# Two attention blocks on eight cores: the causal weights' loads change queue, the first keys are cut first, TensorE gets idle matmuls, and the whole order is written anew

## The chip, the cores and the metric

One Trainium2 chip; the program runs on its 8 cores, and each core takes 4 of the 32 sequences from start to end, with no exchange between cores. Every core reads the same weights. The time is the device time of one launch in microseconds (us), that of the slowest core.

## What is computed

A residual stream `x` of 32 sequences of 512 tokens with 256 features goes through four steps, all behind a layer norm:

```python
x = x + mqa(layernorm(x))          # layer 0: 16 heads of 16, one shared key and value head, full softmax
x = x + fp8_ffn(layernorm(x))      # layer 0: 256x256, x and weight rounded to float8 e4m3, bf16 result
x = x + causal(layernorm(x))       # layer 1: 16 heads of 16, ALiBi bias, causal mask
x = x + lora_ffn(layernorm(x))     # layer 1: W + up_aux @ (lora_up @ (lora_down @ down_aux)), bias
```

Matrix products in float32 are done with operands cut into two parts (upper and lower) of the type fp32r; three products of parts stand for one.

## The kernel before

A sequence is one step `c` of 4 per layer. Scores are worked out twice: a `max` tile (one head, 128 queries by 512 keys) goes to PSUM `ps_max`, and VectorE reduces it to the row maximum; an `exp` tile (keys by queries) goes to PSUM `ps_rest`, and ScalarE takes its exponential into `probs`; `pv` multiplies with the values into the single bank `ps_pv`. A sequence of layer 0 has 64 `max`, 64 `exp` and 16 `pv` steps, one of layer 1 has 64, 40 and 12. `ps_max` has 3 banks, `ps_rest` 4. The maxima enter the `exp` tiles as two more rows of the operand `q_op`: `split` (VectorE) makes two parts, `m` (TensorE) transposes them, `load_m` (a DMA) puts them in place. Heads 0 to 7 lie in partitions 0 to 63 of the operands and heads 8 to 15 in 64 to 127, so a `max` and an `exp` tile of different halves of the heads use different rows of the TensorE array.

`ORDER` is a list of steps written out by hand; every step may have a part on several engines, and each engine runs its parts in the order of the list, waiting on semaphores. `name` is layer 0, `name+` layer 1; `2*a|b` is a, b, a, b. So what stands ahead of a step on its own engine (DMA issues on SP's queue too) must be done or issued first, and positions of steps on different engines say nothing of each other. `ON_VECTOR` lists the cuts and norms that VectorE does in place of GpSimd (POOL).

At the start the order matters most. SP issues the first sequence's load and all of layer 0's constants; then `raw+`, ten DMAs: eight for the raw weights of layer 1 (four small LoRA matrices and `w_qk`, `w_v`, `w_o`, `w_f`, into the unused `probs`) and two that copy ALiBi rows; then `load_x` of the second sequence. VectorE does in its order: `norm1` of the first sequence, the first `weights`, the lower parts of xT and q, `stat1` of the second sequence (two of four), the other `weights`, `split_kv` (the cut of the first keys and values), `stat1` (the other two), the sum and cut of layer 1's feed-forward weight (`lora+`, `cut_whole_f`, which needs TensorE's `lora+`), and then the first `max`. TensorE does `xt`, `qk`, `kv`, `qk`, `v`, `lora+` (which waits for all eight raw loads), and then the first `max`. POOL clears both halves of `q_op`, takes the inverse deviation for `norm1`, and later cuts the other raw weights (`cut+`). `max` number 0 needs its queries (`load_q`) and its keys (`load_k`, three DMAs behind `split_kv`).

At the end the last sequence has only a chain: `pv`, `otr`, `ont`, `out`, `norm2`, `ft`, `ffn`, `store`, in two halves.

## Time and profile before

| what | us |
|---|---|
| median of 3 timed runs | 546.87 (546.73, 546.87, 568.49) |
| the profiled execution, its own time | 544.32 |
| its slowest core (core 3), first to last instruction | 542.1 |
| spans of cores 0 to 7 | 535.8, 535.2, 536.6, 542.1, 538.7, 528.2, 530.0, 535.5 |
| mean granted TensorE clock of cores 0 to 7 | 0.952, 0.949, 0.945, 0.940, 0.946, 0.961, 0.957, 0.952 |
| busy on core 3: TensorE, VectorE, ScalarE, POOL | 492.3, 404.5, 305.1, 224.1 |

The time counts what lies around the span of the slowest core too: 544.32 beside 542.1. One of the three timed runs, 568.49, was disturbed and isn't used. The granted clock is a share of 2.4 GHz; 0.50 is 1.2 GHz. PE is TensorE's matmuls and PEld its weight loads, DVE is VectorE, ACT is ScalarE, SPq the DMA queue of SP.

### The profile page before, as it was taken

To read this page: it belongs to the slowest core of one execution; us is meant where nothing else is said; L and a number is where in the kernel's file an instruction comes from. 1 tells how busy PE (TensorE), PEld (TensorE's weight loads), DVE (VectorE), ACT (ScalarE), POOL (GpSimd) and SP (SyncE) were. 2 spreads that over 40 slices of the span, in tenths; PEclk is the share of its full clock that TensorE was granted. 3 is DMA by queue.
4 is the path that set the end of the run, shared out by engine and by line. 5 is a ranking of instruction groups with operands and counts; after the bars stand their busy time and mean duration, and the time that the engine had idled before them with its cause. 6 is when DMAs were issued, how large, how long until landed. Compare 5 with 4: busy or idle time off the path is not lost.

```text
span 542.1 us, 10242 instructions; the slowest of 8 cores (528.2 to 542.1 us)
## 1 busy us (share of the span) xinstructions
PE 492.3 (91%) x3424; PEld 279.6 (52%) x3424; DVE 404.5 (75%) x1129; ACT 305.1 (56%) x576; POOL 224.1 (41%) x265
## 2 busy tenths in 40 slices
PE   0568999999999999999999979999999999999974
PEld 0324434345544453445644754656755676566664
DVE  5169679779789889897668877786787768886253
ACT  1201286787478866986685515675555565574620
POOL 7049311225582718474582453531627121502403
PEclk9955699899999999999999977999999999999997
DMA  4803660314130163236899784356913157401111
GB/s 117 208 15 59 241 112 3 61 41 60 56 60 3 42 113 50 50 131 115 109 117 160 95 98 59 128 125 75 119 42 48 26 85 117 48 2 42 42 39 39
DMA packets 29963, 42.69 MB, mean 79 GB/s; under 512 B 3990, under 2 KB 18604, under 8 KB 29644
## 3 DMA queue, kind: packets, MB, share of 16 engines
q1 hardware_dynamic: 29656, 41.78, 42.7%
q8 instruction: 27, 0.44, 0.4%
q10 hardware_dynamic: 256, 0.26, 0.3%
q14 instruction: 24, 0.20, 0.2%
HBM read 15.03 MB, written 6.95 MB: 41 GB/s over the span
## 4 chain that ended last, share of the span: by engine, by line
PE 69%; DVE 15%; issue 4%; POOL 4%; SPq 3%; DMA 2%; ACT 2%; ACTq 0%; DVEq 0%; POOLq 0%
PE ps_pv L475 9%; PE ps_rest L1277 8%; PE ps_pv L1299 7%; PE ps_max L442 7%; DVE maxima L800 6%; PE ps_rest L455 6%; PE ps_rest L1309 6%; PE ps_max L1249 6%; PE ps_rest L1340 3%; PE ps_rest L510 2%; DMA xin<-in_x 2%; PE ps_rest L531 2%; SPq L1117 2%; PE ps_rest L1271 2%; PE ps_rest L1325 1%
## 5 line engine op out<-in xcount | busy, mean ns | idle before, releaser
L800 DVE TENSOR_REDUCE maxima<-ps_max 128x1 f32<-128x512 f32 x256 | 160.5, 681 | 29.0 <-PE ps_max L442 28.5
L576 ACT ACTIVATE probs<-ps_rest 128x512 f32<-128x512 f32 x256 | 136.1, 600 | 33.7 <-PE ps_rest L455 32.7
L1617 DVE CUSTOM_DVE_ANT_0 ps_max<-ps_max,mask 128x512 f32<-128x512 f32 (+3 forms) x256 | 120.7, 513 | 34.9 <-PE ps_max L1249 33.0
L442 PE MATMUL ps_max<-k_op,q_op 62*128 62x512 f32 x256 | 106.0, 490 | 9.2 <-DVE maxima L800 4.0
L1398 ACT ACTIVATE probs<-ps_rest 128x512 f32<-128x512 f32 x160 | 87.1, 604 | 47.6 <-PE ps_rest L1277 43.8
L455 PE MATMUL ps_rest<-q_op,k_op 64*128 64x512 f32 x256 | 94.5, 450 | 0.0
L1249 PE MATMUL ps_max<-k_heads,q_op 62*128 62x512 f32 (+3 forms) x256 | 80.3, 383 | 6.2 <-DVE maxima L1617 5.3
L1277 PE MATMUL ps_rest<-q_op,k_heads 64*128 64x512 f32 (+3 forms) x256 | 75.4, 375 | 0.0
L442 PEld LDWEIGHTS ps_max<-k_op,q_op 62*128 62x128 f32 x256 | 46.3, 199 | 48.6 <-DVE maxima L800 33.6
L475 PE MATMUL ps_pv<-probs,v_op 128*32 128x512 f32 x512 | 68.2, 610 | 0.0
L455 PEld LDWEIGHTS ps_rest<-q_op,k_op 64*128 64x128 f32 x256 | 42.2, 186 | 37.1 <-ACT probs L576 17.8
L1249 PEld LDWEIGHTS ps_max<-k_heads,q_op 62*128 62x128 f32 x256 | 42.2, 187 | 36.9 <-DVE maxima L1617 25.0
L1277 PEld LDWEIGHTS ps_rest<-q_op,k_heads 64*128 64x128 f32 x256 | 41.4, 191 | 0.0
L1617 DVE DVE_READ_ACCUMULATOR2_ANT maxima<- 128x1 f32 x256 | 35.9, 140 | 0.0
L1556 POOL TENSOR_SCALAR qparts<-qf 128x512 fp32r<-128x512 f32 x13 | 8.1, 626 | 55.5 <-issue 32.0
L673 POOL TENSOR_SCALAR neg_mean<-meanvar 128x4 f32<-128x4 f32 x8 | 1.6, 197 | 63.4 <-DVE meanvar L832 46.7
L1271 PE MATMUL ps_rest<-identb,maskb 64*128 64x128 bf16 x192 | 27.6, 225 | 0.0
L1340 PE MATMUL ps_rest<-xT,w_qk 128*128 128x512 f32 x96 | 25.7, 406 | 0.0
L1527 POOL TENSOR_SCALAR neg_mean<-meanvar 128x2 f32<-128x2 f32 (+1 forms) x12 | 2.3, 192 | 53.0 <-DVE meanvar L1657 53.0
L1299 PE MATMUL ps_pv<-probs,v_first 128*32 128x512 f32 (+3 forms) x256 | 23.5, 469 | 0.0
L1299 PE MATMUL ps_pv<-probs,v_op 128*32 128x512 f32 (+3 forms) x256 | 22.9, 462 | 0.5 <-ACT oT L1409 0.5
L475 PEld LDWEIGHTS ps_pv<-probs,v_op 128*32 128x32 f32 x512 | 10.9, 108 | 18.5 <-issue 13.2
(176 smaller groups left out, 772.5 us busy)
## 6 DMA issues: line engine op xcount, KB each, us to landing
q_op<-qparts SPq DMA_DIRECT2D x48, 128.0 KB, 4.6
q_op<-qparts SPq DMA_DIRECT2D x24, 256.0 KB, 6.5
k_heads<-qparts SPq DMA_DIRECT2D x24, 256.0 KB, 7.6
w_parts<-k_heads SPq DMA_DIRECT2D x1, 2560.0 KB, 10.1
xin<-in_x SPq DMA_DIRECT2D x4, 512.0 KB, 4.1
xres<-in_x SPq DMA_DIRECT2D x4, 512.0 KB, 4.6
x_mid<-xo SPq DMA_DIRECT2D x4, 512.0 KB, 4.7
xin<-x_mid SPq DMA_DIRECT2D x4, 512.0 KB, 6.0
```

The lines of the kernel that those rows point to most:

```text
L442: pe.matmul(ps_max[:, bank("max", c, k), :], q_op[rows, cp, h % HALF, i * P:(i + 1) * P], k_op[rows, cp, :], start=True, stop=True).then_i ...
L455: pe.matmul(ps_rest[:, bank("exp", b, p), :], k_op[at:at + KB, par, T * P:(T + 1) * P], q_op[at:at + KB, par, s % HALF, :], start=True, st ...
L475: mm = pe.matmul(ps_pv[VW * j:VW * (j + 1), q0:q0 + nq], v_op[:, cp, T, 0, :], probs[:, (NT * n + T) % RING, j, 0:nq], start=(T == 0), sto ...
L576: act.activation(probs[:, n % RING, j, :], ps_rest[:, bank("exp", b, p), :], ACT.Exp).then_inc(ps_out["exp"], 1)
L800: dve.tensor_reduce(at, ps_max[:, bank("max", c, k), :], AX.X, ALU.max).then_inc(ps_out["max"], 1)
L1249: pe.matmul(ps_max[:, bank("max", c, k), 0:keys], q_op[rows, cp, h % HALF, i * P:(i + 1) * P], k_op[rows, cp, h % HALF, 0:keys], start=Tru ...
L1271: pe.matmul(blocks[:, 0:gap + 1:gap, queries], maskb[rows, half, :], identb[rows, at:at + HALF_ROWS].unsqueeze(1).to_broadcast([HALF_ROWS, ...
L1277: mm = pe.matmul(whole[:, block_at * P:block_at * P + nq], k_op[at:at + KB, par, head, T * P:(T + 1) * P], q_op[at:at + KB, par, head, q0: ...
L1299: mm = pe.matmul(ps_pv[VW * j:VW * (j + 1), q0:q0 + nq], v_op[cp][:, T, quad * QUAD + j, :], in_probs(len(GROUPS) * n + group, T, j), star ...
L1340: mm = pe.matmul(ps[:, :], w_qk[:, wp, kt, k * P:(k + 1) * P], xT[:, xp, kt, :], start=(n == 0), stop=(n == len(TERMS) - 1))
L1398: act.activation(probs[:, m % RING, row, :], ps_rest[:, bank("exp", b, p), :], ACT.Exp).then_inc(ps_out["exp"], 1)
L1617: dve.tensor_tensor_reduce(row, row, mask[:, S - keys:S], 1.0, LOWEST, ALU.add, ALU.max, at).then_inc(ps_out["max"], 1)
```

## The change

- `raw+` is split. The eight loads of raw weights go to ACT's queue, behind a wait for the first sequence's load, at the head of ACT's order; the two ALiBi copies stay on SP, later.
- The first keys' and values' cut, `split_kv`, stands ahead of almost all else, and on POOL in place of VectorE. On SP `load_k` and `load_q` of the first sequence go ahead of `load_x` of the second; on VectorE `stat1` of the second sequence, the other `weights` and a cut of xT now stand among the first `max` tiles.
- POOL clears only the first half of `q_op` at the start and the other later (`zero`, after `split_kv`).
- Idle matmuls, whose results nobody reads: 36 `warm` and 4 within `lora+` (zeros, 512 columns, into a bank of `ps_max`) ahead of the first `max`; 64 `fill` (zeros, in rows 64 to 127 of the array, into `ps_pv`) among the first 33 `max` tiles and up to the first `exp` tiles; 30 `keep` (identity and mask, 512 columns) in the tail: 8 between `out` and the first `ft` of the last sequence, 4 between its two `ft`, 18 behind the last `ffn`. VectorE clears 640 columns of bf16 for the zeros before all else.
- `ORDER` is new throughout, and `ON_VECTOR` has 16 entries in place of 20: nine of layer 0 (seven before) and seven of layer 1 (thirteen before).

```diff
-norm1 weights 2*xt qk cut_x split_qk kv qk raw+ clear+ v norm1 cut_x 2*stat1 weights split_kv cut_x 2*stat1 lora+
-6*max split_qk max xt 3*max cut+ max cut_x 2*max load_x 3*max xt max split max 2*load_q max m 8*max kv 2*max load_k
...
+5*warm norm1 warm load_q load_k 3*warm split_kv zero warm load_x 3*warm load_q 4*warm load_q cut+ load_k load_x
+load_m load_q 2*warm load_m 2*load_k load_q norm1 3*warm load_m warm load_q warm load_m warm 2*load_q load_m 2*warm
+load_x raw+ clear+ weights xt 2*warm xt park+ 3*warm qk 2*warm kv qk warm lora+ warm 2*max 2*fill max 2*fill stat1
+3*fill max fill 2*max 3*fill max stat1 fill max 4*fill 2*max fill stat1 2*fill max fill load_m max fill stat1 max
...
+2*keep+ stat2+ cut_ft+ store+ keep+ cut_ft+ keep+ store+ 2*load_op+ keep+ load_op+ bias+ 2*store+ bias+ 2*norm2+
+bias+ ft+ keep+ load_res+ 3*keep+ ft+ 2*ffn+ load_res+ store+ 2*keep+ bias+ 2*keep+|store+ store+ 14*keep+

+        def warm_up(n):
+            for _ in range(n):
+                pe.matmul(ps_max[:, MAX_BANKS - 1, :], idle[:, BANK:BANK + P], idle[:, 0:BANK], start=True, stop=True,
+                          skip_group_check=True).then_inc(parked["warmed"], 1)
+            parked["warm"] += n
+        def fill_up(k):
+            if k == 0:
+                pe.wait_ge(parked["f_cut"], 1)
+            pe.matmul(ps_pv[:, :], idle[HALF_ROWS:P, BANK:BANK + P], idle[HALF_ROWS:P, 0:BANK], start=True, stop=True,
+                      skip_group_check=True).then_inc(parked["filled"], 1)
...
+        def keep_busy():
+            pe.wait_ge(pv_copied, NB * NQUAD)
+            pe.matmul(ps_pv[:, :], identb[:, :], mask[:, :], start=True, stop=True, skip_group_check=True)
...
+        def load_raw():
+            act.wait_ge(ahead["x_loaded"], 16)
...
+            for name, place in places.items():
+                act.dma_start(place, consts[name]).then_inc(raw_in, 16)
```

## Rows read from the trace of the kernel before

**Rows 1.** Windows of core 3: busy us, granted clock, DMA share, GB/s

```profile
0.00:14.00 14.00, 1.67 (x8) 1.57 (x8) 7.79 (x22) 1.96 (x3) 10.57 (x11) 1.00 0.51 121
...
36.00:62.00 26.00, 23.56 (x50) 11.30 (x50) 20.86 (x35) 2.37 (x4) 21.02 (x22) 0.54 0.42 104
...
62.00:520.00 458.00, 444.41 (x3261) 250.09 (x3262) 356.80 (x1027) 295.14 (x558) 186.26 (x222) 0.97 0.44 75
```

**Rows 2.** Timeline of core 3, the start: start, us, engine, line

```profile
0.72 6.96 POOL L906 MEMSET q_op<- 128x4096 f32 x2 [0.29 <-POOLq L1905]
...
5.81 0.38 DVE L832 BATCH_NORM_AGGREGATE meanvar<-stats 128x2 f32<-128x6 f32 x4
...
13.58 3.27 SPq L1117 DMA_DIRECT2D probs<-in_W1T  x1
...
15.78 2.90 PE L510 MATMUL ps_rest<-xT,w_qk 128*128 128x512 f32 x6 [1.50 <-DVE xT L851]
...
20.18 1.56 PE L510 MATMUL ps_rest<-xT,w_qk 128*128 128x512 f32 x6
20.38 0.59 ACT L634 ACTIVATE kvf<-ps_rest 32x512 f32<-32x512 f32 x1 [1.07 <-PE ps_rest L518]
...
27.58 1.01 PE L1226 MATMUL ps_pv<-probs 100*4 100x256 f32 x2 [5.48 <-DMA probs<-in_W1T]
...
29.27 0.75 DVE L827 BATCH_NORM_STATS2 stats<-xin 128x6 f32<-128x256 f32 x2 [9.23 <-DMA xin<-in_x]
...
31.64 0.41 DVE L694 TENSOR_SCALAR kparts<-kvf 32x512 fp32r<-32x512 f32 x1
...
32.79 1.79 SPq L384 DMA_DIRECT2D k_op<-kparts  x3
...
33.83 0.66 DVE L1605 TENSOR_TENSOR probs<-ps_pv,probs 128x512 f32<-128x512 f32 x1
...
36.50 4.13 PE L442 MATMUL ps_max<-k_op,q_op 62*128 62x512 f32 x7 [3.81 <-DMA k_op<-kparts]
```

**Rows 3.** First `exp` tiles on core 2, then core 3: first and last start

```profile
L455 PE MATMUL ps_rest<-q_op,k_op x30: 383/492/790, 53.8 to 79.5; 64*128 64x512 f32 x30
...
L455 PE MATMUL ps_rest<-q_op,k_op x24: 383/478/618, 62.3 to 79.8; 64*128 64x512 f32 x24
```

**Rows 4.** Groups by line on core 3's VectorE, 36 to 62 us

```profile
L800 DVE TENSOR_REDUCE maxima<-ps_max 128x1 f32<-128x512 f32 x31 | 19.1, 679 | 5.4 <-PE ps_max L442 5.4
```

**Rows 5.** Timeline of core 0: `lora+` on TensorE

```profile
22.45 0.59 PE L1226 MATMUL ps_pv<-probs 100*4 100x256 f32 x2
...
24.61 1.13 PE L1231 MATMUL ps_pv<-probs 50*128 50x256 f32 x4 [0.47 <-ACT probs L1387]
```

**Rows 6.** Timeline of core 2: `stat1` of the second sequence

```profile
20.02 0.74 DVE L827 BATCH_NORM_STATS2 stats<-xin 128x6 f32<-128x256 f32 x2
```

**Rows 7.** Timeline of core 3's POOL: the second step of a keys' cut

```profile
61.06 1.26 POOL L696 TENSOR_TENSOR kparts<-kvf,kparts 32x512 fp32r<-32x512 f32 x1
```

**Rows 8.** Timeline of core 3, the tail

```profile
524.14 3.10 PE L1309 MATMUL ps_rest<-w_o,o_cols 128*128 128x256 f32 x24 [1.72 <-DVE o_cols L1700]
...
533.76 4.97 PE L1309 MATMUL ps_rest<-w_f,o_cols 128*128 128x256 f32 x24
...
538.77 0.69 DVE L1687 TENSOR_TENSOR xo<-ps_rest,x 128x512 f32<-128x512 f32 x1 [1.37 <-PE ps_rest L1309]
```

**Rows 9.** Timeline of core 3: `exp` and `max` tiles of different halves

```profile
70.73 0.38 PE L455 MATMUL ps_rest<-q_op,k_op 64*128 64x512 f32 x1
...
70.74 0.38 PE L442 MATMUL ps_max<-k_op,q_op 62*128 62x512 f32 x1
...
70.96 0.39 PE L455 MATMUL ps_rest<-q_op,k_op 64*128 64x512 f32 x1
```

**Rows 10.** Core 3 between the layers: a row of the timeline, and a window

```profile
312.30 4.21 DVE L688 TENSOR_SCALAR xn<-x,neg_mean,rstd 128x256 bf16<-128x256 f32 x4 [0.27 <-POOL rstd L678]
...
315.00:340.00 25.00, 21.60 (x140) 12.73 (x140) 18.43 (x55) 10.63 (x19) 9.82 (x11) 0.73 0.58 70
```

More of the change, by code:

```diff
@@ new lines @@
+2*exp 2*max exp pv exp 2*max 2*exp max pv otr max 2*exp 2*max qk 2*exp 2*max load_q exp pv exp split max 2*exp max
+cut_x max pv exp split_qk cut_x 2*max exp kv max exp max pv m max split_kv exp max exp otr finish exp 2*max exp pv
+2*max exp ffn ont exp max cut_ont 2*max|exp max split 2*exp|exp|max finish pv exp max m max load_x+ exp max 2*out
+stat2 pv exp stat2 2*max exp max exp pv cut_ont stat2 v 2*max 4*exp 2*max exp max exp stat2 load_m max otr qk 2*max
+2*exp max split exp pv norm2 max exp over 2*exp 2*max exp pv exponent m max exp 2*max exp split_qk exp pv load_res
@@ new lines @@
+max exp magic 2*exp|max 3*exp stat1+ max pv exp max load_q exp stat1+ max 2*exp stat1+ max pv otr pv max fp8 2*exp
+max split ft exp 2*max exp pv max norm1+ exp cut_ont max exp cut_x+ max m pv stat1+ exp finish max exp max cut_x+
+max pv finish 2*exp|max ffn load_m otr 2*exp|max max exp pv exp max ont xt+ split 2*max 2*exp m max exp cut_ont exp
+2*max exp pv exp load_q split_qk+ 2*max xt+ otr exp 2*max exp max exp ffn exp max pv ont exp max first+ max load_m
+exp split exp max pv max 2*exp 2*max|exp exp pv 3*exp|max pv exp 2*max m out max exp 2*max exp qk+ 2*exp 2*max
@@ L146 @@
 )
-ONCE = ({"weights": 2, "warm": WARM, "fill": FILL}, {"raw": 1, "clear": 2, "lora": 1, "cut": 1, "park": 1, "first": 1, "aux": 2, "late": 1, "keep": KEEP})
+ONCE = ({"weights": 2, "warm": WARM, "fill": FILL, "zero": 1}, {"raw": 1, "clear": 2, "lora": 1, "cut": 1, "park": 1, "first": 1, "aux": 2, "late": 1, "keep": KEEP})
 MAX_BANKS, REST_BANKS = 3, 4
@@ L547, in body @@
         def body(c, kind, k):
-            if kind == "max":
+            if kind == "warm":
+                warm_up(1)
+            elif kind == "fill":
+                fill_up(k)
+            elif kind == "max":
                 max_tile(c, k)
@@ L903, in gpsimd, with clear_queries @@
     def gpsimd(pool):
-        for par in range(2):
+        def clear_queries(par):
             pool.memset(q_op[:, par, :, :].rearrange("p h s -> p (h s)").bitcast(F32), 0.0).then_inc(q_clear, 1)
+        clear_queries(0)
         pool.wait_ge(ready0, 1)
@@ L949, in body @@
         def body(c, kind, k):
+            if kind == "zero":
+                clear_queries(1)
             if kind in ("norm1", "norm2"):
@@ L1367, in body @@
         def body(c, kind, k):
-            if kind == "max":
+            if kind == "keep":
+                keep_busy()
+            elif kind == "max":
                 max_tile(c, k)
@@ L1484, in body @@
                 exp_tile(c, k)
+            elif kind == "raw":
+                load_raw()
             elif kind == "lora":
```

144 lines of the change are left out of this document (72 added, 72 removed).

## The prediction, made before the result was known

> **What bounds the kernel now.** I read the spans of the eight cores first, then windows along core 3, the slowest, then its timeline at both ends, then the same places on other cores. Three stages differ. From 62 us to 520 us TensorE is busy 444.4 of 458 us, with VectorE at 356.8 [rows 1]: there the time is TensorE's work, its clock, and how well its tiles overlap. Before 62 us TensorE is not the limit. In the first 14 us it works 1.67 us and the DMA engines are half busy [rows 1], and the first `max` tile starts only at 36.50 [rows 2]. From 36 to 62 us VectorE works 20.9 of 26 us, 19.1 of it on 31 reductions of `max` tiles (0.616 each), at a granted TensorE clock of 0.54 [rows 1, 4]. In the tail a chain passes between engines, and the last 24 matmuls of `ffn` take 4.97 us where 24 of the same shape, ten us earlier, take 3.10 [rows 8].
>
> What holds up the first `max`: VectorE waits 9.23 us, to 29.27, for the second sequence's load, which SP issued only behind the raw weights (the last of their issues alone takes 3.27 us, to 16.85); behind that wait stands the first keys' cut at 31.64, though their copy began at 20.38. `lora+` on TensorE also waits, to 27.58, for the raw weights [rows 2]. The delay differs by core: the first `exp` tile starts between 53.8 (core 2) and 62.3 (core 3), mean 58.3 over eight cores, of which the smallest and the largest are shown [rows 3]. On core 2 the second sequence's load was there at 20.02 [rows 6].
>
> **The change part by part.** Sums are made against the profiled execution, 544.32, which is core 3's 542.1 and 2.2 around it; the median is 546.87, 2.55 above, and I put the difference in us on that.
>
> *Up to the first max.* POOL clears one half of `q_op` ahead of the norm, so 3.5 us of its 6.96 go; the statistics are there at 6.2, POOL was busy to 7.7, so 1.5 us are won and the first `qk` starts at 14.3 in place of 15.78 [rows 2]. The `warm` matmuls stand where TensorE had nothing to do, so they cost nothing; those left between `xt`, `qk` and `kv` wait for nothing. What they may give is read from the two `qk` of the start: 2.90 us for the first, 1.56 for the second [rows 2]. So `qk` ends at 15.9, `kv` at 17.4 and the second `qk` at 19.0, at 1.56 each. The copy of keys takes 0.59, to 18.0. The cut on POOL is longer than the 1.15 on VectorE (31.64 to the issue at 32.79), about 1.9 with its second step of 1.26 [rows 2, 7]: 20.0. From the issue of the keys to the first `max` it was 3.7 us (32.79 to 36.50) [rows 2]: 23.7. SP no longer has the second sequence's load ahead of that.
>
> The other path to the first `max` is `lora+`, which stands ahead of it on TensorE and on VectorE. On core 0 its matmuls run from 22.45 to 25.74, 3.3 us [rows 5]; VectorE's sum (0.66) and a two-step cut like the keys' (1.15) add 1.8 [rows 2]. If the raw weights are in by 19.0 that makes 24.1. Are they? Below: on core 2 the load issued behind them was in by 20.02 [rows 6]. Above: 27.58 as on core 3 now [rows 2]. ACT's queue starts its eight issues once the first sequence is in, at about 4.3, beside SP's and not behind them, at a time when the DMA engines are at 0.51 [rows 1]. I take 20, nearer core 2: first reduction at 25.3, with 24 and 33 as ends. ACT itself is held by the issues; if one of them takes 3.27 as on SP [rows 2], the first copies for `xt` wait up to 3 us.
>
> The Trainium skill (Trainium Kernel Development and Optimization, Key Constraints) says that DMAs from SP's, ACT's and POOL's queues run on the same 16 engines and interleave, so that a second issuing engine saves the issue time alone. Applied strictly the raw weights land no sooner on a core whose DMA engines, and not SP, were the limit; the rows can't tell, since on core 3 issues and engines were both slow. It is the first rival below.
>
> *From the first max to the first exp.* On core 3 this took 25.8 us (36.50 to 62.3) [rows 2, 3], 19.1 of it reductions. The same 33 `max` tiles stand ahead in both orders. Now VectorE also does four statistics (two pairs at 0.75 and an aggregate of 0.38: 1.9), the other `weights` (30.02 to 31.64 now: 1.6) and one more cut (1.15 to 1.9) in between [rows 2, 7]: 4.7 to 5.4 longer. Against that the work of TensorE on which VectorE waited 5.4 us [rows 4] is shorter at the high clock: `kv` and its like by up to 1.34 each, the difference of the two `qk`; I take 2.5 back (0 to 5). Result 28 us, first `exp` at 53.3. The `fill` tiles use the array's other rows, as `exp` and `max` of different halves do: one of each starts every 0.23 us together [rows 9]. So 60 of them fit beside a reduction of 0.616 per tile and I cost them at nothing; were they not hidden, at 0.26 each (1.56/6 [rows 2]) they would be 15.6 us of TensorE beside 28 of VectorE, still under it. Mean gain over the cores: 58.3 - 53.3 = 5.0; core 3 gains 9.0 and core 2 nothing.
>
> *The body.* The clock misses 3% of 458 us after 62 us on core 3, 13.7 us, of which 25 x 0.27 = 6.8 lie in one stretch between the layers [rows 1, 10]. What is left behind the first `exp` I take as worth 1 us (0 to 3). The new order puts `max` and `exp` tiles of different halves next to each other more often: counted in the two lists, disjoint neighbours of that kind are 329 after and 317 before. One such pair costs one 0.23 where two tiles in the same rows cost two [rows 9], so 12 x 0.23 = 2.8 us; I take 2 (0 to 4), because other neighbours move too. Everything else in the order I take at nothing, within 4 us either way: of the items on SP, the slack between producer and user is like before (load_m at its shortest 16 TensorE steps against 21). VectorE gets two more jobs in layer 0 and six fewer in layer 1; that costs nothing while TensorE is the bound.
>
> *The tail.* `ffn` at the high clock: 4.97 - 3.10 = 1.9, and the `ft` ahead of it a few tenths: 2.3 us. The 12 `keep` ahead of it stand where TensorE waits for the norm. The 18 behind the last `ffn` don't: at up to 0.26 each they are 4.7 us, and from the last matmul (538.73) to the end there are 3.4 [rows 8]; so up to 1.3 comes back, at the low clock (2.90/6 = 0.48 each [rows 2]) 5.3. I take -1.5 for the tail.
>
> **Sum.** Mean core: -5.0 - 1 - 2 - 1.5 = -9.5. The slowest core stood 6.8 above the mean of the spans (542.1 and 535.3); part of that was its late start, which goes, and what is left is the body's own spread (span less first `exp` is 482.8 on core 2 and 479.8 on core 3), so I put it at 5: -1.8 more. Together -11.3, 533.0 on the profiled scale and 535.6 on the median's; I say 535.0. Two per cent, about what a measurement of this kernel can tell from no change, is 535.9, so this lies on the border.
>
> **The rivals.**
>
> 1. The raw weights don't land sooner, because the DMA engines are the limit on the late cores. For: their share is above half from the start [rows 1], and the last load took 10.7 us from issue to use on core 3. Against: core 2. Then `lora+` at 27.58 on core 3 gives the first reduction at 32.7, first `exp` at 60.7; that core gains 1.6 + 1 + 2 + 1.5 = 6.1: 541. Chance 0.13.
> 2. The idle matmuls don't hold the clock. For: it fell in the body too, where TensorE was busy nearly all the time [rows 1]. Then the body's 1 us and the tail's 2.3 are lost, the 18 `keep` add 5.3, `qk` and `kv` 2.7: about 545. Chance 0.07.
> 3. Slower: more places like that at 312.30, where VectorE normalises for 4.21 us, the next `max` tiles wait, TensorE stands still and then runs 25 us at 0.73 [rows 10]. One costs 4.2 and up to 6.8 of clock: 11 us. Nine pieces of layer 0 on VectorE in place of seven are what could make them. One more place eats up the gain (546); from two on it is slower, 557. Against: the two added pieces are cuts of 1.15 to 1.9. Chance 0.05 for two or more, 0.05 for one.
> 4. Better: the place between the layers gets shorter under the new order, and up to 6.8 of clock and some of the stall come back: 528. For: the steps around it moved. Against: that norm is still VectorE's, and the same tiles stand behind it. Chance 0.15.
>
> **How the numbers follow.** My own sum, 531 to 539, has 0.55, six tenths of it under 535.9 (0.33); rival 4 adds 0.15 there and unknown gains of the new order 0.04: 0.52 for faster by over 2%. Rival 3 gives 0.04 to slower (two places or more, beyond 557.8 only with the clock lost too, I count most of it). The rest, 0.44, is within 2%. The range of 8 in 10 is 527 to 543: it takes in rival 1 and most of rival 4 and leaves out 2 and 3.
>
> **What would show it.** First `max` at 24 to 26 on all cores and `lora+` not waiting for a DMA beyond 20; first `exp` at 52 to 55; first `qk` at 1.6 us; granted clock near 1 from 15 to 62; 24 `ffn` matmuls in 3.1 us; the stall between the layers unchanged. It would be wrong if the first `max` starts together with a raw load's arrival after 27, if VectorE waits among the first `max` tiles for the second sequence, or if the body from first `exp` to the end changes by more than 5 us.

## The result, and the profile after

The changed kernel takes 525.12 us in the median, against 547.23 for the kernel before in the same session: a ratio of 0.959, 95% interval 0.956 to 0.963. It is faster by 4.1%, some 22 us, where I had forecast 535.0 and a range from 527 to 543. (One execution of each kernel was disturbed, 555.94 and 568.49; medians count every execution, ratios only undisturbed ones.) The profiled execution's slowest core is core 5 with 522.0; the mean span of the eight cores fell from 535.3 to 518.6.

Where the 16.7 us of the mean core went is read from the first and last start of a few lines of the kernel on each of the eight cores, averaged:

| mean of eight cores, us | before | after | difference | forecast |
|---|---|---|---|---|
| first `max` starts | 32.7 | 26.8 | -5.9 | |
| first `max` to first `exp` | 25.6 | 34.2 | +8.6 | |
| so first `exp` starts | 58.3 | 61.0 | +2.7 | -5.0 |
| first to last `exp` of layer 0 | 226.9 | 222.1 | -4.8 | |
| last `exp` of layer 0 to first of layer 1 | 11.6 | 9.9 | -1.7 | |
| first to last `exp` of layer 1 | 211.0 | 198.6 | -12.4 | |
| the body, these three together | 449.5 | 430.6 | -18.9 | -3.0 |
| last `exp` to last `pv`, tail | 27.6 | 26.9 | -0.7 | -1.5 |
| slowest core above the mean | 6.8 | 3.4 | -3.4 | -1.8 |

The start, from which I expected most, lost time. The body, whose new order I took at about 2 us, gave nearly all of it, and most of that in layer 1.

The two lines of `exp` tiles on the slowest cores show this without averages. First the kernel before, core 3, the whole run: count, shortest, median and longest duration in ns, first to last start.

```profile
L455 PE MATMUL ps_rest<-q_op,k_op x256: 383/492/792, 62.3 to 288.6; 64*128 64x512 f32 x128
...
L1277 PE MATMUL ps_rest<-q_op,k_heads x256: 271/382/626, 300.0 to 514.6; 64*128 64x128 f32 x64, 64*128 64x512 f32 x32, 64*128 64x256 f32 x32
```

The same lines of the changed kernel, core 5: layer 0 takes 222.7 in place of 226.3, layer 1 200.0 in place of 214.6.

```profile
L478 PE MATMUL ps_rest<-q_op,k_op x256: 383/455/792, 63.3 to 286.0; 64*128 64x512 f32 x128
...
L1313 PE MATMUL ps_rest<-q_op,k_heads x256: 271/372/672, 295.7 to 495.7; 64*128 64x128 f32 x64, 64*128 64x512 f32 x32, 64*128 64x256 f32 x32
```

Windows of the changed kernel's core 5 answer to [rows 1], with the same columns. In the first 14 us TensorE is now busy (`warm`); in the last, long window it is granted 0.98 of its clock, where it was 0.97.

```profile
0.00:14.00 14.00, 9.66 (x40) 4.30 (x40) 6.91 (x24) 1.49 (x2) 5.12 (x8) 1.00 0.54 131
...
36.00:63.00 27.00, 23.05 (x87) 10.58 (x86) 22.47 (x40) 2.07 (x5) 14.89 (x18) 0.64 0.23 53
63.00:500.00 437.00, 425.28 (x3260) 243.35 (x3258) 351.99 (x1017) 294.05 (x559) 193.30 (x232) 0.98 0.45 82
```

The timeline of core 5's start answers to [rows 2] and [rows 5]: ScalarE's queue is blocked for 5.67 us by one issue, so its first copy starts at 14.76; the first `qk` starts at 16.83, later than before, and still takes 2.90. The keys are cut on POOL at 23.20 and `lora+` starts at 23.97 with no wait for a load.

```profile
9.04 5.67 ACTq L1429 DMA_DIRECT2D probs<-in_W1T  x1
...
14.76 1.09 ACT L672 ACTIVATE xT<-ps_rest 128x512 fp32r<-128x512 f32 x2 [12.54 <-issue]
...
16.83 2.90 PE L536 MATMUL ps_rest<-xT,w_qk 128*128 128x512 f32 x6 [4.98 <-DVE xT L882]
...
23.20 0.61 POOL L724 TENSOR_SCALAR kparts<-kvf 32x512 fp32r<-32x512 f32 x1 [15.13 <-ACT kvf L664]
...
23.97 0.59 PE L1260 MATMUL ps_pv<-probs 100*4 100x256 f32 x2
...
28.50 0.76 PE L465 MATMUL ps_max<-k_op,q_op 62*128 62x512 f32 x1 [0.92 <-DMA k_op<-kparts]
...
30.24 1.28 DVE L831 TENSOR_REDUCE maxima<-ps_max 128x1 f32<-128x512 f32 x2
```

VectorE's groups on core 5 from the first `max` to the first `exp` (28.5 to 63.3) answer to [rows 4]. The maxima take 19.5 us as before; the rest is new. Before, this stretch held one cut (1.5 + 0.8) and two short steps; now nine more groups stand below these, and all that isn't a maximum adds up to 11.8 us.

```profile
L831 DVE TENSOR_REDUCE maxima<-ps_max 128x1 f32<-128x512 f32 x31 | 19.5, 680 | 4.2 <-PE ps_max L465 4.2
L822 DVE TENSOR_SCALAR magic<-z 128x512 int32<-128x512 int32 x1 | 2.4, 2410 | 0.0
L858 DVE BATCH_NORM_STATS2 stats<-xin 128x6 f32<-128x256 f32 x4 | 1.7, 421 | 0.6 <-DMA xin<-in_x 0.6
L726 DVE TENSOR_TENSOR xT<-x_cols,xT 128x512 fp32r<-128x512 f32 x1 | 1.5, 1519 | 0.0
L1554 DVE TENSOR_TENSOR k_heads<-probs,k_heads 128x512 fp32r<-128x512 f32 x1 | 1.4, 1401 | 0.0
L1552 DVE TENSOR_SCALAR k_heads<-probs 128x512 fp32r<-128x512 f32 x1 | 0.8, 789 | 0.0
L724 DVE TENSOR_SCALAR xT<-x_cols 128x512 fp32r<-128x512 f32 x1 | 0.8, 781 | 0.0
```

The clock fell all the same. Windows of core 5: from 45 to 60 us it is granted about half, though TensorE is busy for 13.7 of the 15 us. It is at 0.50 from 30 to 36 us too. Added up from first `max` to first `exp` as time times the share not granted, the mean core misses 12.3 us of clock, and 12.0 in the kernel before.

```profile
45.00:50.00 5.00, 4.14 (x16) 1.88 (x17) 4.97 (x7) 0.60 (x1) 4.43 (x4) 0.53 0.32 48
50.00:55.00 5.00, 4.52 (x17) 2.19 (x16) 4.97 (x8) 0.60 (x1) 4.49 (x5) 0.50 0.32 97
55.00:60.00 5.00, 5.00 (x21) 2.12 (x18) 3.31 (x7) 0.59 (x1) 1.42 (x2) 0.50 0.03 10
60.00:65.00 5.00, 5.00 (x24) 2.55 (x23) 2.41 (x5) 1.40 (x3) 1.11 (x2) 0.76 0.37 79
```

The tail answers to [rows 8]: the last 24 matmuls take 3.26 in place of 4.97, and with the `keep` tiles behind them 4.2 us pass from the last `ffn` matmul to the end, in place of 3.4. The norm of [rows 10] is still there, at 2.76 in place of 4.21. Both are timeline rows of core 5.

```profile
308.83 2.76 DVE L718 TENSOR_SCALAR xn<-x,neg_mean,rstd 128x256 bf16<-128x256 f32 x4 [0.44 <-POOL rstd L708]
...
514.57 3.26 PE L1345 MATMUL ps_rest<-w_f,o_cols 128*128 128x256 f32 x24
...
517.67 4.06 PE L1255 MATMUL ps_pv<-mask,identb 128*128 128x512 bf16 x18
```

### The profile page after: what moved, and what is told of

Its sections match the earlier page's. It is cut to its first block, busy times and chain, and to the rows that moved or that the text cites. A ratio compares the mean times of both kernels' runs of the same rounds, so it can differ in the third digit from the quotient of the medians.

```text
span 522.0 us, 10511 instructions; the slowest of 8 cores (513.0 to 522.0 us)
## 1 busy us (share of the span) xinstructions
PE 493.8 (95%) x3558; PEld 280.4 (54%) x3558; DVE 402.9 (77%) x1120; ACT 303.5 (58%) x576; POOL 232.5 (45%) x275
## 4 chain that ended last, share of the span: by engine, by line
PE 74%; DVE 12%; POOL 4%; DMA 3%; issue 3%; ACTq 2%; ACT 1%; SPq 0%; DVEq 0%; POOLq 0%
PE ps_pv L499 9%; PE ps_rest L1313 8%; PE ps_pv L1335 8%; PE ps_rest L478 7%; PE ps_rest L1345 6%; PE ps_max L465 6%; PE ps_max L1285 6%; DVE maxima L831 5%; PE ps_rest L1376 4%; PE ps_rest L557 2%; ACTq L1429 2%; PE ps_rest L1307 2%; DMA xin<-in_x 2%; PE ps_rest L536 2%; PE ps_rest L1361 2%
## 5 line engine op out<-in xcount | busy, mean ns | idle before, releaser
L465 PE MATMUL ps_max<-k_op,q_op 62*128 62x512 f32 x256 | 103.5, 487 | 7.3 <-DVE maxima L831 6.0
L478 PE MATMUL ps_rest<-q_op,k_op 64*128 64x512 f32 x256 | 92.9, 449 | 0.0
L1285 PE MATMUL ps_max<-k_heads,q_op 62*128 62x512 f32 (+3 forms) x256 | 76.3, 375 | 3.9 <-DVE maxima L1669 3.5
L1313 PE MATMUL ps_rest<-q_op,k_heads 64*128 64x512 f32 (+3 forms) x256 | 74.2, 372 | 0.0
L499 PE MATMUL ps_pv<-probs,v_op 128*32 128x512 f32 x512 | 69.4, 613 | 0.0
L465 PEld LDWEIGHTS ps_max<-k_op,q_op 62*128 62x128 f32 x256 | 45.7, 197 | 40.7 <-DVE maxima L831 29.8
L1376 PE MATMUL ps_rest<-xT,w_qk 128*128 128x512 f32 x96 | 27.1, 423 | 0.0
L447 PE MATMUL ps_pv<-xo 64*128 64x512 bf16 x64 | 25.7, 553 | 0.0
L1643 POOL TENSOR_SCALAR o_cols<-o_half 128x512 fp32r<-128x512 f32 x10 | 6.2, 619 | 39.3 <-issue 25.3
L724 POOL TENSOR_SCALAR kparts<-kvf 32x512 fp32r<-32x512 f32 x4 | 2.4, 609 | 43.1 <-ACT kvf L664 43.1
```

The lines of the kernel that those rows point to most:

```text
L465: pe.matmul(ps_max[:, bank("max", c, k), :], q_op[rows, cp, h % HALF, i * P:(i + 1) * P], k_op[rows, cp, :], start=True, stop=True).then_i ...
L478: pe.matmul(ps_rest[:, bank("exp", b, p), :], k_op[at:at + KB, par, T * P:(T + 1) * P], q_op[at:at + KB, par, s % HALF, :], start=True, st ...
L499: mm = pe.matmul(ps_pv[VW * j:VW * (j + 1), q0:q0 + nq], v_op[:, cp, T, 0, :], probs[:, (NT * n + T) % RING, j, 0:nq], start=(T == 0), sto ...
L1285: pe.matmul(ps_max[:, bank("max", c, k), 0:keys], q_op[rows, cp, h % HALF, i * P:(i + 1) * P], k_op[rows, cp, h % HALF, 0:keys], start=Tru ...
L1313: mm = pe.matmul(whole[:, block_at * P:block_at * P + nq], k_op[at:at + KB, par, head, T * P:(T + 1) * P], q_op[at:at + KB, par, head, q0: ...
L1376: mm = pe.matmul(ps[:, :], w_qk[:, wp, kt, k * P:(k + 1) * P], xT[:, xp, kt, :], start=(n == 0), stop=(n == len(TERMS) - 1))
```

## The experiments

Ratios are to the kernel before in the same session, with 95% intervals. "Layer 0" and "layer 1" are first to last `exp`, mean of eight cores.

**1. The two halves of the change.** Four kernels: the changed one without its idle matmuls, its start alone, its body alone, and its raw loads back on SP.

No idle matmuls:

```diff
-WARM, FILL, KEEP, LORA_WARM = 36, 64, 30, 2
+WARM, FILL, KEEP, LORA_WARM = 0, 0, 0, 0
-5*warm norm1 warm load_q load_k 3*warm split_kv zero warm load_x ...
+norm1 load_q load_k split_kv zero load_x ...
```

> The changed kernel without any idle matmul (no warm, fill or keep tiles and none in the lora step), everything else as it is. Theory 1 (the gain comes with the start and its clock): without them the first stages run at the low clock again and the time goes up by about 5 us, to 530 or more. Theory 2 (the gain is the new order of the body): within 1.5 us of the changed kernel's 525. The mean over the cores of the first exp, 61.0 in the changed kernel, tells what the fill tiles do: later by 3 or more if they help, earlier if they were in the way of the maxima.

Measured: 526.33 us, ratio 0.964 (0.954 to 0.974), not to be told from the changed kernel's. The mean span is 520.9 against 518.6: first `exp` 1.1 us earlier without `fill`, layer 0 2.1 longer (the clock not granted there adds up to 5.8 us, and to 2.6 in the changed kernel), the tail behind the last `pv` 0.7 longer. The idle matmuls are worth about 2 us, and the `fill` tiles were in the way of the maxima by 1.

The new start with the old body, without `keep`:

```diff
 5*warm norm1 warm load_q load_k 3*warm split_kv zero ... (the changed kernel's order up to the first exp)
-exp 2*fill exp fill exp fill norm1 2*max load_k exp qk max ... (the changed kernel's body)
+exp 4*fill exp ... (the rest in the order of the kernel before, and its ON_VECTOR)
```

> The changed kernel's start, up to the first exp tile, with raw weights on ACT's queue, keys split first, warm and fill tiles; then the kernel before's order of the body, its choice of what VectorE does, and no keep tiles. Theory 1 (gain from the start and the clock): about 536. Theory 2 (gain from the order of the body): 545 to 549, the same as the kernel before's 547, with the place between the two layers and layer 1 as long as before (layer 1's exps 211 us on the mean core).

The old start with the new body, without idle matmuls:

```diff
 norm1 weights 2*xt qk cut_x split_qk kv qk raw+ ... (the order before, up to the first exp)
-2*exp split exp 2*max stat1 qk max 2*exp ... (the body before)
+3*exp norm1 2*max load_k exp qk max exp ... (the changed kernel's body, and its ON_VECTOR)
```

> The kernel before's code and start up to the first exp tile, then the changed kernel's order of the body and its choice of what VectorE does; no idle matmuls, raw weights still on SP's queue. Theory 1: about 544. Theory 2: 526 to 530, with layer 1's exps at about 199 us on the mean core in place of 211.

Measured: new start 549.31, ratio 1.008 (1.003 to 1.013); new body 527.36, ratio 0.968 (0.960 to 0.975). The gain is the new body: layer 1 took 213.1 with the old body behind the new start, and 198.6 with the new body behind the old start. Layer 0 took 224.4 with the new body alone, so about half of its 4.8 us are the body's, and the idle matmuls' 2.1 are the rest. The mean span of the new body alone is 518.0, of the changed kernel 518.6: on the mean core the new start and the idle matmuls together added nothing. My theory, that the gain comes with the start and its clock, fell here. The lines of `exp` tiles of the new body alone, core 0, show the 223.5 and 201.0 us:

```profile
L453 PE MATMUL ps_rest<-q_op,k_op x256: 383/486/792, 61.7 to 285.2; 64*128 64x512 f32 x128
...
L1275 PE MATMUL ps_rest<-q_op,k_heads x256: 271/382/772, 296.9 to 497.9; 64*128 64x128 f32 x64, 64*128 64x512 f32 x32, 64*128 64x256 f32 x32
```

Raw loads on SP's queue, right behind the constants:

```diff
         def load_raw():
-            act.wait_ge(ahead["x_loaded"], 16)
...
-                act.dma_start(place, consts[name]).then_inc(raw_in, 16)
+                sp.dma_start(place, consts[name]).then_inc(raw_in, 16)
```

> The changed kernel with the eight raw loads issued by SP right behind the constants, in place of ACT, so that ACT is free for the copies of the start. If ACT's blocked issue (5.67 us in one of them) is what made the start late, the first qk begins some 3 us earlier and the first max 2 to 3 us earlier, and the time falls by 2 to 3 us, to 522 or 523. If the DMA engines set when the weights are in, the lora step starts no earlier than 22 and the time stays within 1.5 us of 525; if SP's queue is now what blocks, the second sequence's load and the first max come later and it is 2 to 6 us slower.

Measured: 528.57, ratio 0.970 (0.964 to 0.976), 3.4 us slower than the changed kernel's median. The timeline of its core 3 shows both sides. ScalarE copies at 10.64, and the first `qk` starts at 13.18 and takes 1.64 us, at the high clock. But `lora+` waits 6.36 us for the last raw load (seven of the eight cores wait so, for 2.42 to 8.69 us), and SP's queue issues keys and queries later: the first `max` comes at 29.8 on the mean core, 3.0 later. So ACT's queue was the better place, at the price of a late and slow first `qk`.

```profile
10.64 0.60 ACT L674 ACTIVATE xT<-ps_rest 128x512 fp32r<-128x512 f32 x1 [8.42 <-PE ps_rest L531]
...
13.18 1.64 PE L538 MATMUL ps_rest<-xT,w_qk 128*128 128x512 f32 x6 [1.13 <-DVE xT L884]
...
24.63 1.01 PE L1274 MATMUL ps_pv<-probs 100*4 100x256 f32 x2 [6.36 <-DMA probs<-in_W1T]
```

**2. What in the body? Neighbours, VectorE's load.** In the timeline of TensorE, `max` and `exp` tiles stand in unbroken runs between full-array steps. Summing the time from each run's first tile to the next other matmul gives, on core 5, about 101 us before and 92 after in layer 1: nearly all of that layer's gain lies in these runs. In layer 0 they shrink by some 10 us too, of which 8 come back in `pv` steps. So the next kernels touch those runs.

Alternate `max` and `exp` within each run, in both kernels:

```diff
-... max exp max exp m max exp split_qk exp 2*max 3*exp max exp max pv ...
+... (the same tiles, one exp, one max as evenly as their numbers allow, inside each run)
```

> The kernel before with one thing changed in its order: inside each unbroken run of max and exp tiles on TensorE (106 runs in layer 0, 90 in layer 1) the two kinds alternate as evenly as they can; no other step moves past a tile of another kind, and every engine keeps its jobs. Neighbours in the same half of the array fall from 128 to 33 in layer 0 and from 115 to 52 in layer 1 (the changed kernel: 126 and 108). If what the new order of the body gives is tiles of opposite halves next to each other, this gives more than the change did: in the traces a run is longer by 0.15 us (layer 0) and 0.21 (layer 1) for each same-half neighbour, so 14 and 13 us, to about 520. If the alternation inside the runs is not it, and the gain is where the other steps stand or what VectorE has to do, the time stays at 545 to 549. If VectorE's or ScalarE's pace (a reduction takes 0.68, an exp's activation 0.60) holds the runs, about half of it: 533.

> The changed kernel with max and exp tiles alternating inside each run, as in the kernel before with that edit: same-half neighbours fall from 126 to 25 in layer 0 and from 108 to 56 in layer 1, nothing else moves. If same-half neighbours are what costs, 10 to 25 us faster than 525, 500 to 515; if the runs wait for VectorE's and ScalarE's tiles by now, within 3 us of 525.

Measured: 544.93, ratio 0.991 (0.984 to 0.999), for the kernel before, and 525.05, ratio 0.966 (0.958 to 0.974), for the changed one. Same-half neighbours fell to a quarter in layer 0 and to half in layer 1, and the time hardly moved: by less than 1% in the kernel before, and not at all in the changed one. In the profiles, layer 0 of the kernel before is 1.9 shorter. Its layer 1 is 1.6 longer on the mean core, but with 8.1 us of clock not granted in place of 4.1; on two cores that miss 3.4, as three did before, it takes 208.4 in place of about 210. Neighbours, by which I had costed the order, aren't the reason; the 0.15 and 0.21 us that a fit had given per neighbour were something else that went with them.

Eight of layer 1's VectorE steps on POOL, in the order before:

```diff
-             (1, "cut_ont", 0, 1), (1, "cut_ont", 1, 1), (1, "cut_ft", 0, 2), (1, "cut_x", 0, 1), (1, "norm1", 0, 2),
-             (1, "norm2", 0, 1), (1, "split_qk", 1, 0), (1, "split_qk", 3, 2)   (taken out of ON_VECTOR)
```

> The kernel before with its order, but eight of the layer 1 steps that it gives to VectorE and the changed kernel does not, on GpSimd instead (one cut of x, one first norm, one second norm, two cuts of queries, three cuts of outputs); VectorE has 5 such steps in layer 1, the changed kernel 7, the kernel before 13. If layer 1's 12 us come from VectorE's lighter load, layer 1 falls by 5 to 12 us and the time to 535 to 542, and the stall of 4.2 us at the second norm is gone. If the order of the tiles is what counts, the time stays within 3 us of 547, or rises, since GpSimd takes longer for each cut and the steps stand where VectorE was to do them.

Measured: 550.58, ratio 1.011 (1.002 to 1.021); layer 1 grew from 211.0 to 218.5. On core 5 TensorE waits 2.4 us for one of the cuts that POOL now does, and the clock not granted in layer 1 grew from 4.1 to 8.7 us on the mean core. A lighter VectorE by itself was no gain here, with POOL late in its turn.

**3. Take VectorE's pace away.** Each reduction reads 128 of a `max` tile's columns, so these kernels leave out up to three quarters of a maximum.

```diff
-            dve.tensor_reduce(at, ps_max[:, bank("max", c, k), :], AX.X,
+            dve.tensor_reduce(at, ps_max[:, bank("max", c, k), 0:P], AX.X,
...
-            row = ps_max[:, bank("max", c, k), 0:keys]
+            row = ps_max[:, bank("max", c, k), 0:P]
...
-                           ACT.Exp).then_inc(ps_out["exp"], 1)
+                           ACT.Exp, scale=1.0 / 4096).then_inc(ps_out["exp"], 1)
```

> The kernel before with each reduction of a max tile cut to 128 columns of the tile (it leaves out up to three quarters of the maximum, and the exponent's argument is scaled down so that numbers stay finite); order, steps and TensorE's work are the same. In layer 1 a reduction of 128 columns takes 0.31 us and one of 512 takes 0.71, so VectorE can hardly be what a max tile waits for. If TensorE's stops for VectorE's maxima are what the new order of the body saves (a fit of the runs of max and exp tiles puts 15 us of stops in each layer before and 7 after), this kernel gains 12 us or more in the body from its first exp on, and stands within 6 us of the changed kernel with the same cut. If the gain is in TensorE's own work (pairs, switches between tile kinds) or in waits for ScalarE and DMAs, body times before and after stay 15 us or more apart.

> The changed kernel with the same cut of each reduction to 128 columns. If stops for VectorE are what the new order saves, it gains less than the kernel before with that cut: 3 to 8 us in the body. If not, both gain alike, and the difference of the body, 19.7 us on the mean core from first exp to the end, stays.

Measured: 527.14 and 507.08, still 20 us apart and not within 6 as VectorE's stops alone would have it. In layer 0 the difference between the kernels is gone: 226.9 and 222.1 became 215.3 and 214.9. In layer 1 it stays: 211.0 and 198.6 became 207.4 and 195.8. The start now differs the other way, with the first `exp` at 57.3 and 54.1. The `exp` lines of the kernel before with the cut, core 0:

```profile
L455 PE MATMUL ps_rest<-q_op,k_op x256: 383/491/707, 57.6 to 273.3; 64*128 64x512 f32 x128
...
L1277 PE MATMUL ps_rest<-q_op,k_heads x256: 271/382/772, 285.8 to 498.1; 64*128 64x128 f32 x64, 64*128 64x512 f32 x32, 64*128 64x256 f32 x32
```

and of the changed kernel with it, core 7:

```profile
L478 PE MATMUL ps_rest<-q_op,k_op x256: 383/398/502, 57.5 to 272.1; 64*128 64x512 f32 x128
...
L1313 PE MATMUL ps_rest<-q_op,k_heads x256: 271/372/772, 282.0 to 478.8; 64*128 64x128 f32 x64, 64*128 64x512 f32 x32, 64*128 64x256 f32 x32
```

The start of the kernel before tells something else. From its first `max` to its first `exp` it took 25.6 us on the mean core and still takes 24.7, though VectorE is busy for 10.9 us there in place of 21.1. With the reductions short, TensorE waits 3.8 to 4.1 us on every core for POOL's cut of the second sequence's x, ahead of `kv`, and the last `max` tiles stand behind that (core 0):

```profile
52.63 2.74 PE L518 MATMUL ps_rest<-xT,w_v 128*32 128x512 f32 x6 [4.08 <-POOL xT L696]
...
56.13 2.00 DVE L800 TENSOR_REDUCE maxima<-ps_max 128x1 f32<-128x128 f32 x5 [7.25 <-PE ps_max L442]
```

In layer 1 the cut leaves a 0.31 us reduction and 0.14 for the read of its accumulator. So a second pair went further: 32 columns there, no mask.

```diff
-            row = ps_max[:, bank("max", c, k), 0:keys]
-            dve.nop(nofuse=True)
-            dve.tensor_tensor_reduce(row, row, mask[:, S - keys:S], 1.0, LOWEST, ALU.add, ALU.max,
-                                     at).then_inc(ps_out["max"], 1)
+            row = ps_max[:, bank("max", c, k), 0:32]
+            dve.tensor_reduce(at, row, AX.X, ALU.max).then_inc(ps_out["max"], 1)
```

> The kernel before with layer 0's reductions cut to 128 columns, as in the run with short reductions, and layer 1's to 32 columns without a mask (maxima and masks of their reduction are left out, the exponent's argument is scaled down); all else is the same. With 128 columns layer 1 took 207.4 us before and 195.8 after. If layer 1's gain is pace of VectorE, this falls by 8 or more, to 199 or less, and the difference to the changed kernel with the same cut goes to 4 or less. If it is TensorE's changes between half-array and full-array steps and its other waits, it falls by 4 at most, and 8 or more of the difference stay.

> The changed kernel with the same cut. Layer 1 at 195.8 with 128 columns; with 32, 192 to 195 in either case. The difference of layer 1 to the kernel before with that cut: 4 or less if VectorE's pace is the cause, 8 or more if not.

Measured: 521.50 and 505.66; layer 1 is 201.0 and 193.1. The difference fell from 12.4 to 7.9, between my two answers: at least 4.5 us of layer 1 are VectorE's pace. How much of the rest is, this pair can't tell: TensorE's waits for maxima in layer 1, weight loads and matmuls together, are still 14.0 and 11.5 us on the mean core, from 24.3 and 17.3 with whole reductions.

The waits of TensorE's weight loads show the same from the other side. First the kernel before, core 3, layer 0 and then layer 1 (us in total, times, longest):

```profile
PEld ps_max L442 <- DVE maxima L800: 25.1, 46, 1.3
...
PEld ps_max L1249 <- DVE maxima L1617: 19.0, 42, 3.7
```

then the changed kernel, core 5:

```profile
PEld ps_max L465 <- DVE maxima L831: 21.7, 37, 2.9
...
PEld ps_max L1285 <- DVE maxima L1669: 13.8, 25, 2.6
```

There are a fifth fewer of these waits in layer 0 and two fifths fewer in layer 1. In layer 0 that is little in time: with the matmuls' own waits it is 30.0 and 28.4 us on the mean core, while the weight loads' waits for ScalarE's `probs` grew from 30.7 to 38.6. With 32 columns, 20 are left in layer 1 of the kernel before and 14 in the changed one.

**4. What else in layer 1? The number of runs, one stall.** Layer 1 has 90 unbroken runs of `max` and `exp` tiles before and 75 after (layer 0 106 and 99). Ten joins in the kernel before:

```diff
-... 2*pv+ max+ ffn+ 2*max+ 2*exp+ ...
+... 2*pv+ ffn+ 3*max+ 2*exp+ ...      (ten groups of one or two max+ behind the full-array steps that follow)
```

> The kernel before with ten short groups of one or two max tiles in layer 1 moved behind the full-array steps that follow them, so that these steps stand together: 81 unbroken runs of max and exp tiles in layer 1 in place of 90 (the changed kernel: 75). If each change between tiles in half the array and full-array steps costs, as 15 fewer runs and 10 us would have it, about 0.6 us a run, layer 1 falls by 5 to 6 us, to 204 to 206 on the mean core, and the time to 541. If the number of runs is not it, layer 1 stays within 2 us of 211, or grows, as max tiles then bunch.

Seventeen splits in the changed kernel:

```diff
-... m+ pv+ max+ exp+ ...
+... m+ max+ pv+ exp+ ...   (one max+ ahead of the last of seventeen groups of full-array steps)
```

> The changed kernel with one max tile in layer 1 put ahead of the last of each of 17 groups of adjacent full-array steps: 92 unbroken runs of max and exp tiles in place of 75 (the kernel before: 90). If the number of runs is what layer 1 gained by, layer 1 grows by 8 to 10 us, to 207 to 209, and the time to 533 to 535. If not, it stays within 2 us of 198.6 and the time at 524 to 527.

Measured: joins (81 runs left of 90) 545.66, ratio 0.999 (0.996 to 1.003), layer 1 at 213.5, 2.5 longer, with 6.2 us of clock not granted there in place of 4.1; splits 529.52, ratio 0.966 (0.963 to 0.969), layer 1 at 203.4, 4.8 longer. More runs cost: 4.8/17 = 0.28 us each, half of what I had put on them, so 15 fewer are about 4 us by this run. Fewer runs alone don't give it back, since then the `max` tiles bunch: the waits of `max` matmuls and their weight loads for VectorE, added up over layer 1, went from 24.3 us to 28.7 on the mean core. In the split kernel they are 16.1, and 17.3 in the changed one, so its 4.8 us aren't such waits.

One norm on POOL:

```diff
-             (1, "norm2", 0, 1),   (taken out of ON_VECTOR)
```

> The kernel before with one step moved from VectorE to GpSimd: layer 1's second norm of the first sequence, which holds the max tiles for 4.21 us and is followed by 25 us at a granted clock of 0.73 on the slowest core. If that stall and its clock are layer 1's 12 us, layer 1 falls by 6 to 11 us, to 200 to 205, and the time to 537 to 541. If it is only itself, 2 to 4 us. If GpSimd is late with it in turn, nothing, within 2 us of 547, or slower, by what the first feed-forward step then waits.

Measured: 547.18, ratio 1.000 (0.996 to 1.005). Its expectation rests on a mistake of mine: the step that I moved is the second sequence's, while the 4.21 us of [rows 10] (line 688, which belongs to layer 0's code) are layer 0's last second norm, `(0, "norm2", 0, 3)`, which falls among layer 1's first tiles and is on VectorE in both kernels. That stall stood in this run too (4.38 us on core 3), so it tells only that the other norm is worth nothing: layer 1 is 213.9 on the mean core, with 7.7 us of clock not granted, but 209.8 to 210.0 on the three cores that miss 3.4 of it, as before. Layer 0's last norm off VectorE wasn't tried.

**5. A better version.** The start, by the group of VectorE steps above: the other `weights` put where VectorE waits, the second sequence's cut on POOL.

```diff
-load_x raw+ clear+ weights xt 2*warm xt park+ 3*warm qk 2*warm kv qk warm lora+ warm 2*max ...
+load_x raw+ clear+ weights xt 2*warm xt park+ 3*warm qk 2*warm kv qk weights warm lora+ warm 2*max ...
-ON_VECTOR = {(0, "cut_x", 0, 1), (0, "fp8", 0, 2), ...
+ON_VECTOR = {(0, "fp8", 0, 2), ...
```

> The changed kernel with two of VectorE's jobs taken out of the stretch between its first max and its first exp: the other weights (four steps, 4.0 us there) stand right behind the second qk, where VectorE waits, and the cut of the second sequence (2.3 us) is GpSimd's. If the first exp came late because VectorE is the bound of that stretch (34.2 us against my 28, with 11.8 us of jobs other than maxima in it against 2.7 before), the first exp comes about 6 us earlier, at 55 in place of 61.0 on the mean core, and the time falls to 519 to 521. If the clock or TensorE is the bound there, the first exp and the time stay within 1.5 us. If GpSimd's cut is late in its turn, the gain is 3 to 4.

Measured: 521.85, ratio 0.959 (0.952 to 0.967); first `exp` at 58.7 on the mean core, 2.3 earlier and not 6. VectorE now waits for `max` tiles that stand behind the second sequence's `xt` and `kv` on TensorE (timeline of core 2):

```profile
46.20 1.40 DVE L830 TENSOR_REDUCE maxima<-ps_max 128x1 f32<-128x512 f32 x2 [2.05 <-PE ps_max L464]
...
53.90 2.48 DVE L830 TENSOR_REDUCE maxima<-ps_max 128x1 f32<-128x512 f32 x4 [1.51 <-PE ps_max L464]
...
59.68 1.29 DVE L830 TENSOR_REDUCE maxima<-ps_max 128x1 f32<-128x512 f32 x2 [3.30 <-PE ps_max L464]
```

I overlooked what these steps wait for. On TensorE `xt` waits 1.96 us for POOL's norm, and `kv` 2.05 for the very cut that this run gave to POOL:

```profile
44.54 0.90 PE L528 MATMUL ps_rest<-ident,xin 128*128 128x128 f32 x4 [1.96 <-POOL xin L717]
...
57.19 1.73 PE L543 MATMUL ps_rest<-xT,w_v 128*32 128x512 f32 x6 [2.05 <-POOL xT L725]
```

So a further kernel put those steps later, the run called `best` in advance:

```diff
-... 2*max v fill xt max ... max fill kv max split_qk ... 2*max load_k exp qk max ...
+... 2*max v fill max ... max xt ... max xt 3*fill max fill max split_qk ... 2*max load_k exp kv qk max ...
```

> The changed kernel with the other weights behind the second qk and the cut of the second sequence on GpSimd (as before), and besides the second sequence's two transposes six max tiles later and its kv behind the fourth exp: in the trace of that kernel VectorE waits 2.05, 1.51 and 3.30 us at 44, 52 and 56 us for max tiles that stand behind those steps on TensorE. If these waits are on the path to the first exp, it comes 4 to 6 us earlier, at 53 to 55, and the time is 515 to 518. If the second sequence's own steps are then late for layer 0, the layer's end comes no earlier and the time stays at 520 to 523.

Measured: 526.01, ratio 0.969 (0.965 to 0.973), no gain: the first `exp` came at 59.0, and layer 0 grew by 2.4. The waits weren't on the path that I took them for; on every core the first `exp` now waits for a load of maxima, for 0.31 to 2.10 us.

The version with early `weights` was then run again, beside the changed kernel on the same chip.

> The changed kernel again, for comparison on the same chip as the next: 523 to 527.

> The changed kernel with the other weights behind the second qk and the cut of the second sequence on GpSimd, again: 3 us under the changed kernel on the same chip, 520 to 523, its first exp 2.3 us earlier on the mean core. If the 3.3 us of the first run were the spread of the slowest core alone, within 1 us.

Measured: 524.28 (six runs, 524.00 to 525.44) and 522.61 (six runs, 521.15 to 523.82). The two don't overlap: 1.7 us, 0.3%, better than the changed kernel, with the first `exp` 3.8 us earlier and the mean core 4.5 shorter. It beats both kernels, by less than I had said.

## Why the prediction was wrong

**The step that failed** is the body's: "Everything else in the order I take at nothing, within 4 us either way". It measured about -19 on the mean core. That the kernel came out faster, as forecast, is luck: the terms that the forecast was added up from gave almost nothing. I costed the order by opposite neighbours (-2) and by the slack of a few loads. Alternating them showed that neighbours are worth under 1% in the kernel before and nothing in the changed one. What the new order does instead, as far as the runs show it:
- layer 0 (-4.8): about 2.5 are the body's and 2.1 the idle matmuls'. That VectorE's pace is in it is shown, as with short reductions the two kernels differ by 0.4. In what way isn't: the waits for maxima fell by 1.6 us only, and those for ScalarE grew.
- layer 1 (-12.4): at least 4.5 are that pace too (what goes when the reductions are cut to 32 columns). About 4 are fewer changes between half-array tiles and full-array steps, an estimate from the 0.28 us of the splits, which the joins, where tiles bunch, didn't confirm. The stall behind the norm of [rows 10] is 1.3 us shorter (below), and the clock not granted in layer 1 is 3.0 us in place of 4.1. These are estimates that can overlap, and how they share the rest stays open.
- "that costs nothing while TensorE is the bound" was the wrong argument. TensorE was busy 444 of 458 us [rows 1], and yet part of that busy time was waiting: with short reductions layer 0 of the kernel before fell by 11.6 us, while its idle time from 60 to 280 us, 5.6 us on the mean core, fell by 3.4. (2.8 of the 11.6 can be clock: the share not granted in layer 0 fell from 3.9 to 1.1 us.)

**The start** was mis-sized by 7.7 us on the mean core (-5.0 forecast, +2.7 measured). Three terms of it:
- First `qk` at 14.3 and 1.56 us: it was 16.83 and 2.90 on core 5, and 15.0 on the mean core. I had written that ScalarE is held by the issues, up to 3 us, and left it out of the sum; one issue took 5.67. TensorE stood still for 4.98 us ahead of that `qk`, and the clock had fallen (0.50 from 16 to 20 us). Core 3 fared alike; on the other six `qk` started at 12.9 to 16.0 and took 1.77 at most.
- First reduction at 25.3: 30.24 on core 5, 28.7 on the mean core; the first `max` came at 26.8. On core 5 nothing waited for a raw weight; the late `qk` and the raw weights' cut, 2.2 us where I had 1.15, are what held it. On four other cores `lora+` did wait for the last raw load, for 0.48 to 4.91 us and to 23.17 at the latest, so rival 1 came true in part.
- From first `max` to first `exp`, 28: it was 34.2. I took VectorE for the bound of this stretch in the kernel before, and it was not the only one: with half of its work gone the stretch was 0.9 us shorter, and POOL's cut stood right behind. In the changed kernel VectorE has that cut, and its work beside the maxima is 11.8 us on core 5 (before 2.7), so 9.1 more, where I had 4.7 to 5.4. The raw weights' cut fell into this stretch, the second sequence's cut took 2.3 where I had 1.9 at most, and the other `weights` took 4.0 where I had 1.6, since one of their steps took 2.41 us in place of 0.43 beside POOL. There VectorE's pace does count: with reductions of 128 columns the stretch was 26.8, though the clock not granted in it also fell, from 12.3 to 5.0 us.

**The idle matmuls**, [rows 2] and rival 2: the clock was not "near 1 from 15 to 62" but 0.50 from 16 to 20 and from 30 to 36, and 0.50 to 0.53 from 45 to 60. They gave 2 us in all, 2.1 in layer 0 and 0.7 in the tail, less 1.1 at the first `exp`. From the last `pv` on the tail fell by 1.9 (I had said 1.5; `ffn` took 3.26 us and not 3.1), but last `exp` to last `pv` grew by 1.2.

**The rest.** Rival 4 (the place between the layers) came in part: 1.7 us, and behind the norm of 2.76 us TensorE's `max` tile waits 2.32 (core 5) in place of 3.59 (core 3 before). Rival 3 (more stalls from the added VectorE steps) did not. The 13.7 us of clock that I read off the rounded 0.97 of [rows 1] add up to 11.9 unrounded. The slowest core moved 3.4 nearer to the mean and not 1.8. The test that I had named as fatal, a body that changes by more than 5 us, is the one that struck.

**The second queue.** Going back to SP's queue cost 3.0 us at the first `max`; the issue of the last raw load alone took 3.27 there before [rows 2]. What the sum lacked is that on ScalarE's queue the issue time is also ScalarE's. By the Trainium skill ("Trainium Kernel Development and Optimization", Key Constraints), a second issuing engine saves only issue time. The loss is of that size, but no run here parts issue from landing.

## What to carry to other kernels

Where a profile calls an engine the bound at 97% busy, look at what its tiles wait for inside that busy time. The waits of the weight loads for maxima told of 44 us (35.5 in the changed kernel), and an order in which tiles wait less for the engine that drains them was worth more here than one that pairs them. Cost a moved step on every engine that it runs on, and list all that stands between two milestones on the engine that bounds that stretch. Before believing in a cause that two kernels differ by (neighbours, load of an engine, number of runs), change that alone in each of them.

## What the runs showed of the hardware

- A DMA issue on ScalarE's queue held ScalarE for 5.67 us (core 5) and 5.41 (core 3), at a time when the DMA engines were about half busy; on the other six cores the same issue took 0.78 to 1.85. On SP's queue it took 0.47 to 3.27 us before. So long an issue isn't ScalarE's alone: with raw loads on SP, that of `w_o` took 5.67 there (core 5).
- The clock fell behind a long gap: after 4.98 us without a matmul the granted clock was 0.50 and the first `qk` took 2.90 us; after a gap of 1.13 us (raw loads on SP, core 3) it was 1.00 and `qk` took 1.64, as on all cores of that run, with gaps of 0.22 to 1.32.
- `fill` tiles beside `max` tiles did not hold it: 0.50 from 50 to 60 us, with TensorE busy 9.52 of 10 us there.
- VectorE's `magic` step, 0.43 us with POOL at rest (in the run with early `weights`, at 23.09), took 2.41 while POOL ran two steps. The rows are core 5's: VectorE's ends 0.28 us after POOL's.

```profile
42.26 2.53 POOL L718 TENSOR_SCALAR xin<-xin,neg_mean,rstd 128x256 f32<-128x256 f32 x4 [0.18 <-POOL rstd L708]
...
44.40 2.41 DVE L822 TENSOR_SCALAR magic<-z 128x512 int32<-128x512 int32 x1
44.73 1.80 POOL L1786 MEMSET v_first<- 128x2048 f32 x1
```

From the step's start to the end of the memset it is 2.13 us, and 2.41 less 0.43 is 1.98. The Trainium skill ("SBUF — State Buffer", SBUF: two separate sides) says that VectorE, in an operation with a two-port mode or with two SBUF inputs, and POOL take a shared pair of ports as an exclusive lock for a whole instruction, so that the later one blocks fully. The rows agree with such a block; that this step runs in a two-port mode no run here shows.
